# Attention block with a quantised FFN on one core: three early maxima banks, a first tile loaded in pieces, an own FFN table for iteration 0, and a tail in free banks

**Profile.** The page is one execution under the profiler, slowest core; times in us unless marked ns, Lnnn a source line. Parts: engine busy times, 40 slices in busy tenths (PEclk is TensorE's granted clock), DMA queues, the critical chain, the costliest instruction groups (busy, mean ns, idle before and its releaser), DMA issues.

```text
span 1271.4 us, 32677 instructions
## 1 busy us (share of the span) xinstructions
PE 1225.1 (96%) x11851; PEld 827.8 (65%) x11852; DVE 1031.0 (81%) x2587; ACT 908.6 (71%) x1555; POOL 875.1 (69%) x1033
## 2 busy tenths in 40 slices
PE   4999998979999999999999999999999999999988
PEld 3444443438677767677777777777777677777763
DVE  8877776768788888888888898888888888888862
ACT  4433433439788878887878898888888887878880
POOL 1333323227777777888888888888888888888882
PEclk9999999989999999999999999999999999999999
DMA  8799989776747485656667676757685766667555
GB/s 268 226 244 258 260 239 237 203 212 142 145 97 160 105 145 114 151 113 147 131 142 156 129 151 129 155 105 157 117 169 118 161 117 145 131 140 154 116 118 126
DMA packets 422319, 201.32 MB, mean 158 GB/s; under 512 B 327056, under 2 KB 390544, under 8 KB 421648
## 3 DMA queue, kind: packets, MB, share of 16 engines
q1 hardware_dynamic: 409312, 179.32, 64.1%
q10 hardware_dynamic: 12848, 19.93, 5.2%
HBM read 76.03 MB, written 44.30 MB: 95 GB/s over the span
## 4 chain that ended last, share of the span: by engine, by line
PE 65%; DMA 3%; ACT 3%; POOL 2%; issue 2%; DVE 2%; SPq 1%; ACTq 0%
PE bank L1653 22%; PE bank L1667 12%; PE bank L1631 10%; PE pair L241 5%; PE pair L1593 5%; PE bank L1675 4%; PE pair L1607 3%; PE pair L1675 2%; DMA p_t<-row 1%; POOL row L1338 1%; PE bank L1690 1%; DMA a_rows<-a_rows 1%; ACT probs L1390 1%; PE bank L294 1%; ACT row L1414 1%
## 5 line engine op out<-in xcount | busy, mean ns | idle before, releaser
L1400 ACT ACTIVATE p<-pair,s_exp 128x512 f32<-128x512 f32 (+1 forms) x384 | 243.5, 634 | 151.2 <-PE pair L1593 144.7
L1338 POOL TENSOR_TENSOR row<-row 128x896 f16<-128x896 f32 (+1 forms) x128 | 256.8, 2010 | 25.5 <-ACT row L1414 25.4
L1171 POOL TENSOR_TENSOR probs<-p,probs 128x512 f16<-128x512 f32 x192 | 221.1, 1158 | 6.8 <-ACT probs L1390 6.6
L1390 ACT CAST probs<-p 128x512 f16<-128x512 f32 (+1 forms) x384 | 215.1, 560 | 7.6 <-POOL p L1332 7.5
L1653 PE MATMUL bank<-shared,wg 128*128 128x256 f16 x1536 | 200.0, 273 | 0.7 <-DVE fu L1531 0.5
L1653 PE MATMUL bank<-shared,wu 128*128 128x256 f16 x1536 | 199.2, 273 | 0.0
L1667 PE MATMUL bank<-wd,fuse 128*128 128x512 f16 x768 | 193.1, 378 | 0.8 <-DVE ff_out L1517 0.8
L1332 POOL TENSOR_SCALAR_AFFINE_SELECT p<-p 128x128 f32<-128x128 f32 (+1 forms) x256 | 109.0, 428 | 103.0 <-ACT p L1400 100.8
L1536 DVE TENSOR_REDUCE row_top<-pair 128x1 f32<-128x896 f32 (+1 forms) x128 | 147.5, 1152 | 25.7 <-PE pair L1611 24.4
L1653 PEld LDWEIGHTS bank<-shared,wg 128*128 128x128 f16 x1536 | 144.3, 98 | 33.6 <-DMA shared<-xn_parts 1.3
L1653 PEld LDWEIGHTS bank<-shared,wu 128*128 128x128 f16 x1536 | 142.2, 98 | 19.5
(11 more groups left out here) (166 smaller groups left out, 2112.3 us busy)
## 6 DMA issues: line engine op xcount, KB each, us to landing
q_st<-q_parts SPq DMA_DIRECT2D x192, 64.0 KB, 2.3
k_st<-k_parts SPq DMA_DIRECT2D x192, 64.0 KB, 1.9
v_parts<-res SPq DMA_DIRECT2D x8, 1056.0 KB, 6.3
v_sb<-v_parts SPq DMA_DIRECT2D x64, 132.0 KB, 2.2
xn_parts<-x_t SPq DMA_DIRECT2D x16, 512.0 KB, 6.6
shared<-xn_parts SPq DMA_DIRECT2D x16, 512.0 KB, 4.7
res<-in_L_attn_x SPq DMA_DIRECT2D x16, 512.0 KB, 4.0
out<-shared SPq DMA_DIRECT2D x32, 256.0 KB, 2.5
```

The source lines that it names most:

```text
L1171: ops.tensor_tensor(probs[n % 2][:, LO, at], p32[e % RING][:, 0:UNIT_WIDTH[u]], probs[n % 2][:, HI, at], ALU.subtract).then_inc(signal, 1)
L1338: nc.gpsimd.tensor_tensor(row16[r][:, w:2 * w], row32[r][:, :], row16[r][:, 0:w], ALU.subtract).then_inc(row_lo, 1)
L1390: nc.scalar.copy(probs[n % 2][:, HI, u * 512:u * 512 + w], p32[e % RING][:, 0:w]).then_inc(p_hi, 1)
L1400: nc.scalar.activation(p32[e % RING][:, 0:w], st_bank[u % 2][:, 0:w], ACT.Exp, scale=s_exp[:, :]).then_inc(exp_done, 1)
```

**Timings so far.**

| what | value |
|---|---|
| time, median of 3 (lowest, highest) | 1274.52 us (1270.1, 1280.29) |
| the profiled execution, its span | 1273.23 us, 1271.4 us |
| busy over the span: PE, DVE, ACT, POOL | 96%, 81%, 71%, 69% |
| PE busy in 0 to 25 us | 9.00 us |
| PE busy in 200 to 250, in 250 to 275 us | 47.14 us, 20.91 us |
| PE busy in 275 to 300 us, granted clock | 21.10 us, 0.83 |
| PE busy in 600 to 1000 us, granted clock | 399.44 us, 1.00 |
| PE busy in 1200 to 1245 us | 41.02 us |
| PE waited in 190 to 400 us: for the turned maxima's low part (POOL, L287) | 1.0 us |
| the same stretch: for the exponentials of the first head (ACT, L1400), in all | 1.4 us |
| the same stretch: for a transposed row (DMA into p_t) | 2.4 us |

**Task.**

```python
xn = layernorm(x)                       # x: 4 x 1024 x 512, f32
q, k, v = xn @ Wq.T, xn @ Wk.T, xn @ Wv.T          # 16 heads of 32
probs = softmax(causal(q @ k.T / sqrt(32)))        # 64 (batch, head) pairs, 1024 x 1024
attn = (probs @ v) @ Wo.T
fuse = silu((xn @ fp8(gate_w)) * gate_scale) * ((xn @ fp8(up_w)) * up_scale)   # inner width 1536
out = x + attn + (fuse @ fp8(down_w)) * down_scale
```

**Change tried.** It does five things. The first x tile and Wq are loaded in four pieces each, with statistics and the maximum of a piece taken as it lands, and both are split into f16 parts and transposed by halves. The early maxima use three banks instead of four, one block a chunk instead of two, so that the turned maxima (moved from chunk 2 to chunk 4 of tile 5) have bank 7 for themselves and no wait for their copy is left. The FFN parts from 10 on are rounded one third of a tile earlier, and the FFN's maxima and factors with them. Iteration 0 has its own gate and up steps, and a few steps of every head move by one. In the tail, the last head's values and the second half of the last down projection go to banks of their own.

```diff
-            18: ((6, 0), (6, 1), (6, 2)), 19: ((6, 3), (6, 4), (6, 5)), 20: ((6, 5), (6, 6), (6, 7)),
-            21: ((6, 8), (6, 9), (6, 10)), 22: ((7, 9), (7, 9), (7, 10)), 23: ((7, 11), (7, 11), (7, 11))}
-MAXIMA_AT, SPREAD_AT, FACTORS_AT = (7, 8), (7, 10), (7, 10)
+            **{3 * t + i + (t > 2): ((t, 3 * i + 1), (t, 3 * i + 2), (t, 3 * i + 3))
+               for t in range(2, NT - 1) for i in range(3)},
+            9: ((2, 10), (2, 11), (2, 11)), 22: ((6, 10), (6, 11), (6, 11)), 23: ((7, 8), (7, 9), (7, 10))}
+TURN_AT = 4
+MAXIMA_AT, SPREAD_AT, FACTORS_AT = (6, 9), (6, 11), (7, 8)
...
-EARLY_MAXIMA = ({c: (2 * (c - 3), 2 * (c - 3) + 1) for c in range(3, 7)},
-                {c: (2 * (c - 4), 2 * (c - 4) + 1) for c in range(4, 8)})
+EARLY_MAXIMA = ({c: (c - 3,) for c in range(3, 11)},
+                {c: (c - 2,) for c in range(2, 10)})
...
-E_STEP = {0: (0,), 2: (1,), 4: (2,), 12: (3,), 14: (4,), 16: (5,)}
+E_STEP = {0: (0,), 2: (1,), 3: (2,), 12: (3,), 14: (4,), 16: (5,)}
...
-HIGH_STEP = {2: (0,), 4: (1,), 6: (2,), 14: (3,), 16: (4,), 18: (5,)}
+HIGH_STEP = {1: (0,), 4: (1,), 6: (2,), 14: (3,), 16: (4,), 18: (5,)}
-LOW_DVE_STEP = {4: (0,), 16: (3,), 21: (5,)}
-ROW_SCORES_STEP = {2: (0,), 6: (1,)}
+LOW_DVE_STEP = {4: (0,), 17: (3,), 21: (5,)}
+ROW_SCORES_STEP = {1: (0,), 6: (1,)}
...
-MAX_HIGH_STEP = {1: (0,)}
+MAX_HIGH_STEP = {0: (0,)}
...
+GATE_FIRST = {2: (0,), 4: (1,), 16: (2,), ..., 65: (11,)}
+UP_FIRST = {3: (0,), 6: (1,), 26: (2,), ..., 68: (11,)}
+FIRST_FF = {**EARLY_FF, "gate": GATE_FIRST, "up": UP_FIRST}
...
-        early_banks = (bank[0], bank[1], bank[6], bank[7])
+        early_banks = (bank[0], bank[1], bank[6])
...
+            for i in range(NB):
+                sp.dma_start(x_in[:, i:i + 1, :], ...).then_inc(x_first[i], 16)
+            for i in range(KC):
+                sp.dma_start(w_raw[0][:, i:i + 1, :], ...).then_inc(w_first[i], 16)
...
+                if m == 0:
+                    for i in range(KC):
+                        dve.wait_ge(w_first[i], 16)
+                        nc.vector.tensor_reduce(w_quarter[:, i:i + 1], w_raw[0][:, i, :], AX.X, ALU.max,
+                                                apply_absolute_value=True).then_inc(quarter_max, 1)
+                    dve.wait_ge(quarter_max, KC)
+                    nc.vector.tensor_reduce(w_max[:, at], w_quarter[:, :], AX.X, ALU.max).then_inc(pow_link, 1)
...
-                    pe.wait_ge(w_hi_done if n < 2 else w_lo_done, m + 1)
+                    if m == 0 and n % 2 == 0:
+                        pe.wait_ge(w_hi_half if n < 2 else w_lo_half, 1)
+                    else:
+                        pe.wait_ge(w_hi_done if n < 2 else w_lo_done, m + 1)
...
-                            wait(pe, rows.mt_copied, head)
...
-                        if head == 1 and c == 2:
+                        if head == 1 and c == TURN_AT:
...
+            pe.wait_ge(row_exp, 2 * NH)
+            pe.wait_ge(exp_done, NE * NH - 1)
             for i in range(4):
-                values(NH - 1, 3, i)
+                values(NH - 1, 3, i, last_banks[0])
...
             for i in (5, 4):
-                values(NH - 1, 3, i)
+                values(NH - 1, 3, i, last_banks[1])
             down(0, DOWN_PIECES - 1, NIT - 1)
 
-            pe.wait_ge(dn_link, 2 * NIT - 1)
+            pe.wait_ge(fu_done, FC * NIT)
             for piece in range(DOWN_PIECES):
-                down(1, piece, NIT - 1)
-
+                down(1, piece, NIT - 1, ff_bank[0])
```

More of the change, by code:

```diff
@@ L67 @@
             5: ((1, 9), (1, 10), (1, 11)),
-            **{3 * t + i: ((t, 3 * i + 1), (t, 3 * i + 2), (t, 3 * i + 3)) for t in range(2, NT - 2) for i in range(3)},
-            18: ((6, 0), (6, 1), (6, 2)), 19: ((6, 3), (6, 4), (6, 5)), 20: ((6, 5), (6, 6), (6, 7)),
-            21: ((6, 8), (6, 9), (6, 10)), 22: ((7, 9), (7, 9), (7, 10)), 23: ((7, 11), (7, 11), (7, 11))}
-MAXIMA_AT, SPREAD_AT, FACTORS_AT = (7, 8), (7, 10), (7, 10)
+            **{3 * t + i + (t > 2): ((t, 3 * i + 1), (t, 3 * i + 2), (t, 3 * i + 3))
[3 more added lines that the diff above has]
+MAXIMA_AT, SPREAD_AT, FACTORS_AT = (6, 9), (6, 11), (7, 8)
 WEIGHTS_KEPT = {(0, 1): 0, (0, 5): 1}
-FF_LOADED = {(1, 0): (3, 4), (1, 7): (5,), (1, 8): (6,), (1, 10): (7,), (2, 0): (8,),
-             **{(t, c): (3 * t + 3 + i,) for t in range(2, NT - 2) for i, c in enumerate((7, 8, 10))},
-             (NT - 2, 2): (21,), (NT - 2, 8): (22,), (NT - 2, 9): (23,)}
+FF_LOADED = {(1, 0): (3, 4), (1, 7): (5,), (1, 8): (6,), (1, 10): (7,), (2, 0): (8,), (2, 7): (9,),
+             (2, 8): (10,), (2, 10): (11,), (3, 0): (12,),
+             **{(t, c): (3 * t + 4 + i,) for t in range(3, NT - 2) for i, c in enumerate((7, 8, 10))},
+             (NT - 2, 7): (22,), (NT - 2, 8): (23,)}
 X_LOADED = {**{(t, 2): t + 2 for t in range(1, NT - 2)}, (0, 7): 2}
@@ L193, in of_ffn @@
         if 0 <= i < NIT:
-            found += [(f, i) for f in (LATE_FF if i >= LAG else EARLY_FF)[what].get(at, ())]
+            found += [(f, i) for f in (LATE_FF if i >= LAG else EARLY_FF if i else FIRST_FF)[what].get(at, ())]
     return found
@@ L357, in prepare @@
         w_loaded = [sem(f"w_loaded{m}") for m in range(4)]
+        x_first = [sem(f"x_first{i}") for i in range(NB)]
+        w_first = [sem(f"w_first{i}") for i in range(KC)]
+        quarter_max = sem("quarter_max")
+        w_hi_half = sem("w_hi_half")
+        w_lo_half = sem("w_lo_half")
+        x_hi_half = sem("x_hi_half")
+        x_lo_half = sem("x_lo_half")
         small_loaded = sem("small_loaded")
@@ L447, in load_weights @@
                              ).then_inc(w_loaded[m], 16)
-            sp.dma_start(x_in[:, :, :], x_v[0:1].rearrange("a p k d -> p (a k) d")).then_inc(x_loaded, 16)
-            for m in range(3):
+            for i in range(NB):
+                sp.dma_start(x_in[:, i:i + 1, :], x_v[0:1, :, i:i + 1, :].rearrange("a p k d -> p (a k) d")
+                             ).then_inc(x_first[i], 16)
+            for i in range(KC):
+                sp.dma_start(w_raw[0][:, i:i + 1, :], weights[0][i * P:(i + 1) * P, :].rearrange("(c p) k -> p c k", p=P)
+                             ).then_inc(w_first[i], 16)
+            for m in (1, 2):
                 load_weights(m)
@@ L606, in x_high @@
                 wait(act, xlo_done, t)
[L607 to L608 removed]
+                if t == 0:
+                    nc.scalar.copy(x_part[:, HI, 0:2, :, :].rearrange("p k i f -> p i k f"),
+                                   xn[:, :, 0:D // 2].rearrange("p i (k f) -> p i k f", f=P)).then_inc(x_hi_half, 1)
+                k0 = 0 if t else 2
+                nc.scalar.copy(x_part[:, HI, k0:KC, :, :].rearrange("p k i f -> p i k f"),
+                               xn[:, :, k0 * P:D].rearrange("p i (k f) -> p i k f", f=P)).then_inc(xhi_done, 1)
             def copy_weights(m):
@@ L686, in norm_statistics @@
             def norm_statistics(t):
-                dve.wait_ge(x_loaded, 16 * (t + 1))
+                wait(dve, x_loaded, 16 * t)
                 wait(dve, factor_link, FACTOR_LINKS * t)
                 for i in range(NB):
+                    if t == 0:
+                        dve.wait_ge(x_first[i], 16)
                     last = nc.vector.bn_stats(stats[:, i, :], x_in[:, i, :])
@@ L747, in weights_low @@
             def weights_low(m):
+                if m == 0:
+                    dve.wait_ge(w_hi_half, 1)
+                    nc.vector.scalar_tensor_tensor(w_part[0][:, LO, :, 0:D // 2], w_raw[0][:, :, 0:D // 2],
+                                                   w_inv[:, 0:1], w_part[0][:, HI, :, 0:D // 2], ALU.mult,
+                                                   ALU.subtract).then_inc(w_lo_half, 1)
+                    dve.wait_ge(w_hi_done, 1)
+                    nc.vector.scalar_tensor_tensor(w_part[0][:, LO, :, D // 2:D], w_raw[0][:, :, D // 2:D],
+                                                   w_inv[:, 0:1], w_part[0][:, HI, :, D // 2:D], ALU.mult,
+                                                   ALU.subtract).then_inc(w_lo_done, 1)
+                    return
                 dve.wait_ge(w_hi_done, m + 1)
@@ L760, in _, with first_x_low @@
                 nc.vector.memset(k_rows[3 * DK:3 * DK + 2, :], MSCALE).then_inc(k_ones_set, 1)
[L761 to L766, removed]
+            def first_x_low(half):
+                dve.wait_ge(x_hi_half if half == 0 else xhi_done, 1)
+                part = slice(2 * half, 2 * half + 2)
+                nc.vector.tensor_tensor(x_part[:, LO, part, :, :].rearrange("p k i f -> p i k f"),
+                                        xn[:, :, half * D // 2:(half + 1) * D // 2].rearrange("p i (k f) -> p i k f", f=P),
+                                        x_part[:, HI, part, :, :].rearrange("p k i f -> p i k f"),
+                                        ALU.subtract).then_inc(xlo_done if half else x_lo_half, 1)
             norm_statistics(0)
@@ L773, in _ @@
             copy_weight_piece(0, 1)
```

(19 more changed lines are left out.)

42 lines of the change are left out of this document (26 added, 16 removed).

**After the run.** New time over old: 0.9861, so faster.

| | kernel before | changed kernel |
|---|---|---|
| first measurement, median | 1276.12 us (4 runs, 1270.1 to 1280.29) | 1257.03 us (4 runs, 1256.84 to 1258.24) |
| second measurement, median | 1272.68 us (13 runs, 1269.78 to 1279.15) | 1258.42 us (6 runs, 1257.32 to 1262.45) |
| span of the profiled execution | 1271.4 us | 1255.1 us |

The ratio is 0.9861 (95% interval 0.9823 to 0.9900) in the first measurement and 0.9884 (0.9855 to 0.9912) in the second: 1.2 to 1.4% faster.

The account below looks back on a forecast made before the run. PE was taken to bound nearly the whole span, so its gaps were added: 1.7, 5.4, 4.5, 2 and 2.9 less 0.5 us gave 16, of which 15 were kept, for 1259.5 us, range 1251 to 1268.

Parts of the forecast that it names:

- The start: Before the first projection: loads in pieces and transposes by halves let it begin earlier, 1.7 us gained.
- The early maxima: Before head 1's first block: the 2.86 us wait, the slow matmuls behind it and 1.0 us for POOL go, 5.4 us.
- The change of stage: Before the first scores: with FFN parts moved forward, the last chunk's low part ends the stage near 271.2 us, 4.5 us gained.
- Iteration 0: First attention iteration: FFN matmuls fill 1.4 us of waits for exponentials and less is lost to the clock, together 2 us.
- The moved steps: In all 64 heads: some gain may be lost, so 15 of 16 us kept; 0.3 us more per head loses 19.
- The tail: End of the kernel: bank waits of 2.16 and 0.79 us go, 2.9 us gained, less perhaps 0.5 for a transposed row.
- The wait for a transposed row: In the tail: a transposed row is now waited for, perhaps 0.5 us lost.

**Why the prediction was right, and where its terms were off.**

The prediction was 1259.5 us from a sum of gaps in PE's work, with 1 us taken off for the steps moved in all heads. The changed kernel took 1257.03 us in one measurement and 1258.42 in another, where the kernel before took 1276.12 and 1272.68. **The main cause is that PE stands idle less in the stage that projects and in its change to the attention stage.** From tile 4 to the first scores PE's way became 8.2 us shorter (121.9 to 113.6 us), of 14.3 us in the second measurement and 19.1 in the first.

- *The start, 1.7 us expected.* Right. The first projection began 1.73 us earlier. With the start alone put back the changed kernel took 1260.58 us instead of 1258.42, as if the head start were kept to the end, though the 2.2 us between the two are not clear of the spread of the runs.
- *The early maxima, 5.4 us expected, 4.5 found.* The sum took away the wait before head 1's first block, the half-clock stretch behind it and the wait for POOL. The mechanism held: with the four banks and the early turn put back, the waits of 1.0 and 2.9 us and the half-clock stretch returned, and the stage grew by 4.4 us. The term was too large because the sum counted only the waits that go. With three banks PE meets a new wait of 2.0 us in chunk 5 of tile 5. DVE is late there, and was late in the kernel before as well, for a reason that the prediction did not look for: a 2.34 us operation of DVE on Wo runs beside a small operation of POOL, which takes 2.31 us instead of 0.20 (in the kernel before another of the same chain, 2.25 instead of 0.23), and POOL's factors, ACT's normalisation and DVE's low parts come late with it. Moving that one operation gave 1255.58 us on top of the change, and 1269.24 against 1273.21 on the kernel before, where it made the stage 3.7 us shorter by itself. The earlier FFN parts have a share too: with their old order the new wait was 1.05 us in the one profile taken.
- *The change of stage, 4.5 us expected.* 3.75 us found. DVE's last FFN part and the factors ended the stage; with the parts' old order put back the 5.0 us gap returned and the change of stage took 3.76 us more, while the stage before it became 1.4 us shorter. A gap of 1.2 us is left at the hand-over in every profile with the new order, which the sum did not count.
- *Iteration 0, 2 us expected to be gained.* **This step failed.** The sum had FFN matmuls filling PE's waits for exponentials and a smaller loss to the clock. Instead PE needed 3.1 us more from the first scores to head 2's turned maxima (26.09 against 23.03; 2.6 in a second pair of profiles). The table of its own gave nothing: put back, the kernel took 1257.22 us. It takes 1.8 us of a wait for the exponentials away, and PE waits for DVE's maxima and FFN products in its place. The clock did not come out better either: the mean granted clock over this stretch was 0.84 in both profiles before, 0.80 and 0.87 after. About 1.0 to 1.4 us of the loss come with the steps moved in every head, by taking them out of the changed kernel and by adding them to the one before; PE also waits 0.9 us for a cast of POOL at the start of the stage, for which the kernel before did not wait; with that cast earlier and the steps back, another wait grew by 1.0 us (2.5 instead of 1.5). The rest was not pinned to one part.
- *The moved steps, taken as a risk of 1 us lost.* The sign was wrong. Between the turned maxima of heads 6 and 57 they gain 1.3 us (means of ten and four profiles; 1.6 us without two that waited once for the row of maxima), and in the tail 0.8 to 1.7. Without them the changed kernel took 1263.47 us, 5.1 us more, of which the stages explain about 1 us; alone on the kernel before they gave 1.4 us (ratio 0.9988, 0.9976 to 1.0000). PE was busy for 399.4 of 400 us with either, so such a gain cannot be read from the busy time of a stretch.
- *The tail, 2.4 us expected, 3.6 found.* From head 57's turned maxima to the late projections it took 118.3 instead of 121.9 us. With the banks alone put back it took 120.05 us, so they give 1.7 us of it. The rest comes with the moved steps, which alone took the tail of the kernel before from 121.9 to 120.2 us; that it is the low part on DVE, which frees the old bank earlier, is argued from the code. The wait for a transposed row that was expected with 0.5 us was 0.24.

By stages, with a second pair of profiles, the gains are 2.0 (start), 4.5 (tile 4 to the warming matmuls), 3.8 (change of stage), 0.1 (head 2 to head 6), 1.7 (to head 57) and 3.7 (tail), less 2.6 in the first two heads: with the roundings 13.1 us, where the medians differ by 14.3. The first pair of profiles differed by 16.3 us, of which some 4 were a chance wait of 2.4 us for a transposed row in iteration 1 of the kernel before, with a stretch of 3.4 us at a granted clock of 0.51 behind it; a second profile of the same kernel did not have it.

The prediction was near in part by luck, because errors on both sides met: iteration 0, the early maxima and the change of stage gave nearly 7 us less than it took for them, the moved steps and the tail some 3 to 4 us more. What is left between the stages and the medians, 1 to 2 us, was not assigned; both kernels have waits for DMAs that differ from execution to execution. The times lost by putting back one part at a time (2.2, 6.1, 5.1, 5.1, 0.6 and -1.2 us, together 17.9) do not add up to the gain of 14.3 either; the parts act on each other and the medians hold such waits, so that the stages are the better account.

**What to carry to other kernels.**

Add up an engine's gaps where a change acts, but for each wait that goes, ask which wait stands behind it: why its releaser is late counts for more than which buffer it is waited on, and here one operation of DVE, moved by a tile, gave 3.7 us in a stage in which new banks and a new order of the blocks gave 4.4. Where an engine waits for several others in turn, as PE does in the first heads, filling one gap can move it and shorten nothing. Take a second profile of the unchanged kernel before a wait at a DMA is put down to a change.

**What the runs showed of the hardware that was not expected.**

- A small operation of POOL (128x4, 0.20 to 0.23 us alone) took 2.22 to 2.31 us beside DVE's operation on two operands in SBUF (128x2048, 2.34 us), at 188 to 193 us in the kernels with that operation in tile 4 and at 221 to 226 us with it moved, and ended within 0.1 us of it.
- A gap in PE can cost more than its length. The gap of 2.86 us in the kernel before was followed by twelve matmuls in 4.29 us instead of 2.75, with a granted clock of 0.59 over 205 to 209 us, thus for the most part at the lower of its two levels, 1.2 GHz. So it was in all four profiles with that gap. Gaps of 1.91 and 2.03 us near the same place were followed by twelve in 2.75 us at the full 2.4 GHz in five profiles of six.
- The kernel before varied from 1269.2 to 1280.3 us over its executions, the changed one from 1256.8 to 1262.5. The largest waits that come and go between its traces and those of its variants are for DMAs: for a transposed x tile (1.6 to 4.6 us in all), for a transposed row (up to 3.4 us) and for the row of maxima (none or 1.3 to 1.4 us).
